# New engine orders, the rounding of 1 + exp on ACT, norm arithmetic on DVE, and padded delta rows in DRAM

### What is the reference?

```python
h = layernorm(x) * (1 + ca) + sa
xc = silu(conv4(h) + conv_b)                    # depthwise, 4 taps
delta = softplus(xc @ Wd.T + bd)
Bm, Cm = xc @ Wb.T, xc @ Wc.T                   # 16 states
H[t] = exp(-exp(log_a) * delta[t]) * H[t-1] + delta[t] * xc[t] * Bm[t]
y[t] = sum over states of H[t] * Cm[t]
x = x + ga * ((y * sigmoid(h @ Wg.T + bg)) @ Wo.T + bo)
h = layernorm(x) * (1 + cb) + sb
weights = softmax over the 2 largest of h @ gate, 0 elsewhere
x = x + gb * sum over e of weights[e] * ((silu(h @ w0[e]) * (h @ w1[e])) @ wo[e])
```

### Which lines change?

It changes five things.

- The lists of all engines are new.
- For chunks 1 to 4 the rounded value (1 + exp) - 1, which the softplus needs, is made by ACT in two passes in place of one GpSimd instruction; the addition and subtraction after it stay on GpSimd.
- In both norms the addition of eps and the product -mean * rstd go from GpSimd (three small instructions) to DVE (two); the power -0.5 stays on GpSimd.
- The rows of the delta scratch in DRAM are 2 * 512 + 128 floats apart, 4,608 bytes in place of 4,096; what is transferred is the same.
- TensorE's loop can take pieces of a kind "fill"; its list has none.

The lists of PE (its first lines) and ACT (whole), and the code:

```diff
     "pe": """
-        norm1:0 proj:0 gate:0 z:0 b:0 c:0 norm1:1 conv:1 gate:1 z:1 c:1 norm1:2 conv:2 sum:0 norm1:3 sum:0 b:1 sum:0
-        z:2 conv:3 sum:0 c:2 attn:0 gate:2 norm1:4 sum:1 norm2:0 z:3 logits:0 sum:1 up:0*2 wT:0 up:0*4 sum:1 b:2
-        lin:0*2 down:0 lin:0 sum:1 down:0 lin:0 up:0 c:3 attn:1 down:0 lin:0 down:0 lin:0 up:0 gate:3 lin:0 down:0*2
-        lin:0 up:0 down:0 lin:0 up:0 lin:0 down:0 norm2:1 down:0 lin:0 up:0 sum:2 logits:1 down:0 lin:0 down:0 lin:0
...
+        norm1:0 z:0 b:0 proj:0 c:0 norm1:1 gate:0 conv:1 z:1 c:1 sum:0 gate:1 norm1:2 sum:0 conv:2 b:1 sum:0 z:2 sum:0
+        attn:0 norm2:0 logits:0 c:2 gate:2 norm1:3 wT:0 sum:1*2 up:0*6 sum:1 lin:0*3 down:0 lin:0 up:0 down:0*3 lin:0
+        up:0*2 lin:0 up:0 down:0 lin:0*3 down:0*2 lin:0 down:0*2 b:2 up:0*2 lin:0 sum:1 up:0*3 attn:1 down:0 lin:0*3
+        up:0 conv:3 norm2:1 z:3 lin:0 logits:1 down:0*4 lin:0 wT:1 down:0 sum:2 up:1*2 down:0 up:1*3 lin:1*2 down:1
...
     "act": """
-        tok1:0 norm1:0 weights:0*4 gate:0 xc:0 z:0 c:0 exp:0 ln:0 tok1:1 norm1:1 tok1:2 conv:1 gate:1 decay:0 z:1
-        decay:0 exp:1 decay:0 ln:1 decay:0 c:1 decay:0 norm1:2 decay:0 tok1:3 decay:0*6 norm1:3 tok1:4 decay:0*4
-        conv:2 decay:1*2 z:2 decay:1 exp:2 decay:1 ln:2 decay:1*2 c:2 decay:1 conv:3 decay:1 tok2:0 decay:1 norm1:4
-        decay:1*2 gate:2 norm2:0 decay:1 z:3 top:0 decay:1 exp:3 decay:1 ln:3 decay:1 up:0*2 wT:0 up:0*2 decay:1
-        decay:2*5 up:0*3 decay:2 c:3 decay:2*2 up:0 gate:3 tok2:1 up:0*2 norm2:1 up:0 decay:2*3 top:1 up:0 conv:4
-        up:0*2 wT:1 up:0 decay:2*2 up:0 up:1*2 yT:0 up:1 decay:2 z:4 decay:2 exp:4 decay:2 ln:4 decay:3 up:1 decay:3*2
-        up:1*2 decay:3 up:1 decay:3*2 up:1 decay:3 up:1 gate:4 tok2:2 up:1*2 decay:3 norm2:2 decay:3*2 up:1*3 top:2
-        decay:3*2 up:1*2 wT:2 up:2 decay:3*2 up:2 yT:1 up:2*2 decay:3 c:4 decay:3 decay:4*2 up:2 decay:4*3 up:2*2
-        decay:4 up:2*2 tok2:3 norm2:3 up:2*3 top:3 up:2*3 wT:3 decay:4 up:2 up:3*2 decay:4*3 yT:2 up:3*2 decay:4*5
-        up:3*2 decay:4 up:3*5 tok2:4 up:3 norm2:4 up:3*2 top:4 up:3*2 wT:4 up:4 yT:3 up:4*15 yT:4""",
+        tok1:0 norm1:0 weights:0 xc:0 z:0 exp:0 ln:0 tok1:1 c:0 norm1:1 weights:0 gate:0 weights:0*2 conv:1 decay:0*2
+        z:1 decay:0*2 exp:1 decay:0*3 tok1:2 decay:0 ln:1 decay:0*5 c:1 gate:1 norm1:2 decay:0*3 conv:2 decay:1 z:2
+        decay:1*3 exp:2 ln:2 tok2:0 norm2:0 decay:1*3 top:0 decay:1 c:2 tok1:3 gate:2 decay:1*2 wT:0 norm1:3 decay:1*3
+        up:0*4 decay:1*2 up:0*6 decay:1 decay:2*2 up:0*5 decay:2*2 up:0 tok2:1 conv:3 norm2:1 z:3 top:1 decay:2 exp:3
+        wT:1 decay:2*4 ln:3 decay:2 up:1*4 yT:0 decay:2*2 tok1:4 up:1*2 decay:2*2 c:3 decay:2 up:1*4 decay:2 decay:3*2
+        gate:3 up:1 decay:3*3 up:1*4 decay:3 tok2:2 decay:3 norm2:2 up:1 top:2 decay:3*5 wT:2 up:2*2 yT:1 up:2*2
+        norm1:4 decay:3*2 conv:4 up:2*2 decay:3*2 z:4 exp:4 ln:4 up:2*5 tok2:3 up:2 norm2:3 gate:4 decay:4*2 top:3
+        decay:4 c:4 up:2*2 decay:4*4 wT:3 decay:4*2 up:2*2 up:3*2 decay:4*4 up:3*2 yT:2 up:3 decay:4*3 up:3*4 tok2:4
+        up:3 norm2:4 top:4 up:3*3 wT:4 up:3*3 up:4*6 yT:3 up:4*10 yT:4""",
...
@@ -187,12 +176,12 @@
         stats = sb("stats", [P, 2, L // P, 6])
         mv1 = sb("mv1", [P, L // P, 2])
         mv2 = sb("mv2", [P, L // P, 2])
-        veps = sb("veps", [P, 2, L // P])
         shift1 = sb("shift1", [P, L // P])
         shift2 = sb("shift2", [P, L // P])
         rstd1 = sb("rstd1", [P, L // P])
         rstd2 = sb("rstd2", [P, L // P])
         mhalf = sb("mhalf", [P, JT])
+        veps = sb("veps", [P, 2, L // P])
         xn1 = sb("xn1", [P, JT, P])
         xn2 = sb("xn2", [P, JT, P])
         zbuf = sb("zbuf", [P, 2, TC])
@@ -245,7 +234,7 @@
             dve_set act_set pe_set pool_set w_hi w_lo mod_ready fold_ready proj_ready proj_taken diag_ready
             act_full act_free dve_full b_full
             aggr1 stat1 veps1 rstd1_ready shift1 xn1_ready biased tap conv_done xc_ready
-            za_ready ze_ready zu_ready t_ready soft_ready zl_ready delta_ready dx_ready
+            za_ready ze_ready one_up zu_ready t_ready soft_ready zl_ready delta_ready dx_ready
             delta_out dx_out
             decayed mixed scanned hc_ready summed yg_ready
             x2_ready aggr2 stat2 veps2 rstd2_ready shift2 xn2_ready h2_hi_ready h2_lo_ready
@@ -405,6 +394,11 @@
                     if c > 0:
                         act.wait_ge(s["delta_ready"], c)
                     nc.scalar.activation(ze[:, 0:w], za[:, 0:w], ACT.Exp, scale=-1.0).then_inc(s["ze_ready"], 1)
+                    if c > 0:
+                        act.wait_ge(s["ze_ready"], c + 1)
+                        nc.scalar.activation(zu[:, 0:w], ze[:, 0:w], ACT.Identity, bias=1.0).then_inc(s["one_up"], 1)
+                        act.wait_ge(s["one_up"], c)
+                        nc.scalar.activation(zu[:, 0:w], zu[:, 0:w], ACT.Identity, bias=-1.0).then_inc(s["zu_ready"], 1)
                     if c == 0:
                         act.wait_ge(s["small_in"], 16)
                         nc.scalar.activation(neg_a[:], small[:, C_LOGA:C_LOGA + NG], ACT.Exp).then_inc(s["act_set"], 1)
@@ -491,6 +485,9 @@
                 dve.wait_ge(s["aggr" + q], TILES[c + 1])
                 for j in tiles:
                     dve.bn_aggr(mv[:, j, :], stats[:, int(q) - 1, j, :]).then_inc(s["stat" + q], 1)
+                own = slice(TILES[c], TILES[c + 1])
+                dve.wait_ge(s["stat" + q], TILES[c + 1])
+                dve.tensor_scalar(veps[:, int(q) - 1, own], mv[:, own, 1], EPS, None, ALU.add).then_inc(s["veps" + q], 1)
 
             setup(dve.memset(zeros[:], 0.0))
             setup(dve.memset(hT[:, 0:PAD], 0.0))
@@ -503,6 +500,13 @@
                 if kind == "stat1":
                     dve.wait_ge(s["x_in" if c else "x0_in"], 16)
                     statistics("1", c, mv1)
+                if kind in ("shift1", "shift2"):
+                    q = kind[5]
+                    mv, rstd, shift = (mv1, rstd1, shift1) if q == "1" else (mv2, rstd2, shift2)
+                    own = slice(TILES[c], TILES[c + 1])
+                    dve.wait_ge(s[f"rstd{q}_ready"], c + 1)
+                    dve.scalar_tensor_tensor(shift[:, own], mv[:, own, 0], -1.0, rstd[:, own], ALU.mult,
+                                             ALU.mult).then_inc(s["shift" + q], 1)
                 if kind == "rep":
                     for rep, col in ((wb_rep, C_WB), (wc_rep, C_WC)):
                         src = small[:, col:col + NS].rearrange("p (n i) -> p n i", i=1).to_broadcast([P, NS, GC])
@@ -640,21 +644,15 @@
                 J = w // P
                 if kind in ("stat1", "stat2"):
                     q = kind[4]
-                    mv, rstd, shift = (mv1, rstd1, shift1) if q == "1" else (mv2, rstd2, shift2)
+                    rstd = rstd1 if q == "1" else rstd2
                     own = slice(TILES[c], TILES[c + 1])
-                    ve = veps[:, int(q) - 1, own]
-                    pool.wait_ge(s["stat" + q], TILES[c + 1])
-                    pool.tensor_scalar(ve, mv[:, own, 1], EPS, None, ALU.add).then_inc(s["veps" + q], 1)
-                    pool.tensor_scalar(shift[:, own], mv[:, own, 0], -1.0, None, ALU.mult).then_inc(s["veps" + q], 1)
                     pool.wait_ge(s["pool_set"], 1)
-                    pool.wait_ge(s["veps" + q], 2 * (c + 1))
-                    pool.tensor_tensor(rstd[:, own], ve, mhalf[:, 0:J], ALU.pow).then_inc(s[f"rstd{q}_ready"], 1)
-                    pool.wait_ge(s[f"rstd{q}_ready"], c + 1)
-                    pool.tensor_tensor(shift[:, own], shift[:, own], rstd[:, own], ALU.mult).then_inc(s["shift" + q], 1)
+                    pool.wait_ge(s["veps" + q], c + 1)
+                    pool.tensor_tensor(rstd[:, own], veps[:, int(q) - 1, own], mhalf[:, 0:J],
+                                       ALU.pow).then_inc(s[f"rstd{q}_ready"], 1)
                 if kind == "sft":
                     pool.wait_ge(s["ze_ready"], c + 1)
                     pool.wait_ge(s["act_free"], evicted(("z", c, 0)))
-                    pool.tensor_scalar(zu[:, 0:w], ze[:, 0:w], 1.0, 1.0, ALU.add, ALU.subtract).then_inc(s["zu_ready"], 1)
                     pool.tensor_tensor(zr[:, 0:w], zr[:, 0:w], ze[:, 0:w], ALU.add).then_inc(s["t_ready"], 1)
                     pool.wait_ge(s["zu_ready"], c + 1)
                     pool.wait_ge(s["t_ready"], c + 1)
@@ -742,11 +740,19 @@
             pe.wait_ge(s["const_in"], 16)
             pe.wait_ge(s["dense_in"], 16)
 
+            next_turn = 0
             for kind, c, k in pieces("pe"):
                 n = c * NG + k
                 w = SZ[c]
                 tiles = range(w // P)
                 piece = (kind, c, k)
+                next_turn = act_turn.get(piece, next_turn - 1) + 1
+                if kind == "fill":
+
+                    if next_turn >= PA:
+                        pe.wait_ge(s["act_free"], evicted(act_order[next_turn - PA]))
```

(46 more changed lines are left out.)

18 lines of the change are left out of this document (13 added, 5 removed).

### What did one profiled run look like?

The page is one execution under the profiler, slowest core; times in us unless marked ns, Lnnn a source line. Parts: engine busy times, 40 slices in busy tenths (PEclk is TensorE's granted clock), DMA queues, the critical chain, the costliest instruction groups (busy, mean ns, idle before and its releaser), DMA issues.

```text
span 314.2 us, 3937 instructions
## 1 busy us (share of the span) xinstructions
PE 250.5 (80%) x935; PEld 139.1 (44%) x935; DVE 204.8 (65%) x413; ACT 203.0 (65%) x317; POOL 184.3 (59%) x226
## 2 busy tenths in 40 slices
...
GB/s 244 386 18 195 174 229 233 240 241 293 155 219 249 252 150 135 208 230 228 242 82 134 155 165 204 269 215 35 0 1 142 233 246 20 0 1 72 98 2 17
DMA packets 17959, 50.37 MB, mean 160 GB/s; under 512 B 2152, under 2 KB 3320, under 8 KB 17552
## 3 DMA queue, kind: packets, MB, share of 16 engines
...
...
## 4 chain that ended last, share of the span: by engine, by line
PE 40%; DMA 20%; issue 12%; ACT 11%; POOL 8%; DVE 5%; SPq 1%; DVEq 0%; POOLq 0%; ACTq 0%
DMA pair<-delta_rows 18%; PE p_dve L837 11%; PE p_out L847 10%; ACT L334 5%; POOL hc L673 4%; PE p_act L828 4%; PE p_act L830 3%; PE p_act L829 3%; DVE h L586 2%; ACT silu_up L456 2%; PE p_act L768 2%; PE p_y L796 2%; POOL zu L657 1%; DMA hid<-in_mod 1%; ACT pair L429 1%
## 5 line engine op out<-in xcount | busy, mean ns | idle before, releaser
L673 POOL TENSOR_TENSOR hc<-h,cb 128x512 f32<-128x512 f32 (+1 forms) x80 | 85.2, 1074 | 31.4 <-DVE h L586 28.1
L628 DVE TENSOR_TENSOR hid<-silu_up,p_dve 128x512 f32<-128x512 f32 (+1 forms) x80 | 45.9, 576 | 62.2 <-PE p_dve L837 38.0
L429 ACT ACTIVATE pair<-pair,neg_a 128x512 f32<-128x512 f32 (+1 forms) x80 | 49.5, 633 | 46.2 <-DMA pair<-delta_rows 46.0
L837 PE MATMUL p_dve<-h2w,w 128*128 128x512 f32 (+1 forms) x160 | 71.6, 537 | 7.7 <-POOL h2w L715 7.7
L586 DVE TENSOR_TENSOR_SCAN h<-pair,h,p_dve 128x512 f32<-128x512 f32 (+1 forms) x64 | 73.2, 1144 | 1.7 <-DVE p_dve L571 0.7
L847 PE MATMUL p_out<-hid,wo 128*128 128x512 f32 (+1 forms) x160 | 70.9, 526 | 0.3
L334 ACT ACT_TABLE_LOAD x53 | 68.0, 1283 | 1.6 <-PEq L893 0.7
L715 POOL TENSOR_TENSOR h2w<-h,wrow 128x512 f32<-128x512 f32 (+1 forms) x40 | 42.3, 1061 | 38.0 <-PE p_dve L837 20.2
L456 ACT ACTIVATE silu_up<-p_act 128x512 f32<-128x512 f32 (+1 forms) x80 | 39.7, 510 | 37.4 <-PE p_act L830 30.8
L571 DVE TENSOR_TENSOR p_dve<-pair,p_b 128x512 f32<-128x512 f32 (+1 forms) x80 | 46.3, 579 | 17.6 <-DMA pair<-delta_rows 11.3
L828 PE MATMUL p_act<-h_hi,w_hi 128*128 128x512 f32 (+1 forms) x80 | 48.2, 602 | 9.1 <-ACT silu_up L456 8.8
...
## 6 DMA issues: line engine op xcount, KB each, us to landing
...
```

The costliest lines, as they stand in the source:

```text
L429: nc.scalar.activation(slot, slot, ACT.Exp, scale=neg_a[:, g:g + 1]).then_inc(s["decayed"], 1)
L628: dve.tensor_tensor(hid[:, n % NU, 0:w], silu_up[:, n % NSU, 0:w], bank_[:, 0:w], ALU.mult).then_inc(s["multiplied"], 1)
L673: pool.tensor_tensor(hc[:, n % NHC, 0:w], h[:, k, 0:w], cb[:, c % 2, 0:w], ALU.mult).then_inc(s["hc_ready"], 1)
L837: pe.matmul(bank_[:, 0:w], w1[:, k * P:(k + 1) * P], h2w[:, e % NHW, 0:w], start=True, stop=True).then_inc(s["dve_full"], 1)
```

### How long did it take before?

| | us |
|---|---|
| median of 3 runs | 314.31 (312.57 to 315.57) |
| the profiled execution: its time | 316.08 |
| its span | 314.2 |
| PE busy in the span | 250.5 (80%) |
| DVE busy | 204.8 (65%) |
| ACT busy | 203.0 (65%) |
| POOL busy | 184.3 (59%) |
| mean granted TensorE clock | 0.911 of full speed |

### What was expected?

It took the delta-row broadcast as the bound up to about 105 us and TensorE from 267 us. Pitch, sooner deltas, table loads, norm work (perhaps 1 us) and order summed to 13 to 15 us: 301 us, range 284 to 314.

### Did it help?

Faster: a run takes 8.5% less time than it did.

| | before | after |
|---|---|---|
| median, us | 314.48 (312.57 to 315.57) | 287.44 (286.56 to 288.49) |
| ratio | | 0.9148, 95% interval 0.9093 to 0.9202 |
| span of the profiled execution, us | 314.2 | 285.5 |
| PE busy in the span, us | 250.5 | 240.0 |
| PE idle in the span, us | 63.7 | 45.5 |

The kernel is 27 us faster. The number of matmuls is the same (935), so the 28.7 us between the two spans split without a rest: PE is idle 18.2 us less, and the same work keeps it busy 10.5 us less, because more of it runs at the full granted clock. The kernel before was timed anew beside each later set of runs (medians from 310.92 to 313.6 us). The traced execution of the kernel before was a slow one (316.08 us, with its granted clock among the lower ones), so the two traces may differ by a few microseconds more than fast executions do, which the ratios with their intervals compare.

A forecast was written before the change was run, and what follows sets the result against it.

The forecast's parts named there:

- The order: In the engines' lists: first chunk's routing ahead of the later norms feeds TensorE earlier and lifts its clock; 1 to 2 us.
- The sum: All priced gains of the change added together: 13 to 15 us, giving a predicted time of 301 us.
- The sooner deltas: Rounding moved from GpSimd to ACT: each large chunk's delta about 1.9 us sooner, two on the chain; 4 us.
- The pitch: Delta rows in DRAM: a 512-byte gap helps only if rows 4,096 bytes apart collide; 5 to 6 us if rate rises a tenth.
- The broadcast's share of the chain, 57 us: Broadcast of the delta rows, awaited up to about 105 us: 18% of 314 us in the chain of waits.
- The table loads: On ACT: some 45 loads instead of 53 save 10 us of its time, a fifth, 2 us, on the chain.
- The way to a slower time: Strictly ordered lists fitted to arrivals that don't come make TensorE wait behind bunched products: 320 us; slower given 0.13.

### Why was the prediction right in its direction and half in its size?

**The main cause is the order of the pieces, all engines' lists together.** With the new lists alone, rounding and norm arithmetic on GpSimd and 4,096-byte rows as before, the kernel took 287.17 us beside 311.04 of the kernel before (ratio 0.9285, interval 0.9211 to 0.9358). The whole change took 287.44 us (0.9148, 0.9093 to 0.9202). By the ratios the lists give 7.2 of the 8.5 per cent. The rest, 1.4 per cent or some 4 us between two sets of runs, is left for the other parts; the moved arithmetic inside the new lists, timed in one set, gave 2.1 us.

**How the order makes it.** The first chunk's routing and expert products come ahead of the front work of later chunks: the first product with w1 starts at 79.7 instead of 97.5 us, while the convolution of the fourth chunk goes from 53.9 to 98.9 us and that of the fifth from 123.4 to 172.5, in between products. Between 80 and 105 us PE then works 23.6 of 25 us at the full granted clock, where it worked 17.8 at 0.65. Over the span it idles 18.2 us less, half of that after 105 us, and the same matmuls keep it busy 10.5 us less at the higher clock. When the store of the first chunk's routing weights and its broadcasts were put back in SyncE's new list, so that the first product started at 92.4 us, the kernel took 307.75 us; PE's waits for those weights added up to 18.7 us. When the new order was kept only up to about 108 us, that product started at 82.4 us and the kernel still took 314.20 us beside 312.94 of the kernel before: the front work that had been put off was done at once behind the cut, and the second chunk's weights left 12 us later than under the new lists, behind the fourth chunk's stores. So in these runs an early start was needed, and a place for the put-off work between later products as well.

**The order was priced at 1 to 2 us.** This is the step that failed. The forecast saw the mechanism (routing first, PE fed sooner, a higher clock) and gave it one of the smallest terms of its sum; it measured 22 to 24 us, by the ratio or by the medians. The windows of before showed what there was to win: between 50 and 105 us PE worked 34.8 of 55 us at a clock of 0.64 to 0.80, and idled 20. The new order took 6 of those 20 us; the rest of its gain is the clock, and idle time outside that stretch. The forecast read the windows only as a sign that the broadcast was the limit, and priced the other parts by their share in the chain of waits, without asking whether they would let the expert products start sooner.

**The range held by its width.** The sum was 13 to 15 us and the change brought 27. Of the sum, 12 to 13 us were put on parts that aren't the main cause. That 287.44 us lies between 284 and 314 is owed to 30 us of range, not to the sum.

**The sooner deltas were priced at 4 us.** The price of the instruction was right: two passes of 0.63 us beside GpSimd's addition instead of 1.94, and a chain from exponent to last step of 3.4 us instead of 5.3. Its effect wasn't. With the moved arithmetic alone in the old lists the deltas of the second and third chunk came about 2 us later, and the kernel took 315.43 us beside 311.04. The second chunk's shift, put on DVE behind other work, came 2.0 us later than on GpSimd, and the delta stood behind a scan in DVE's list when its inputs were ready. What the instruction won on the chain was not kept, because the next piece of the list didn't come sooner.

**The pitch was priced at 5 to 6 us if it raised the rate by a tenth.** It didn't: between 50 and 67 us, with the transfer engines full, 4,608 bytes gave 233 GB/s, and 4,096 bytes gave 239 in the kernel before and 247 with the new lists alone. The changed kernel with 4,096-byte rows took 285.03 us. The page of the Trainium skill "DMA: Bandwidth & Descriptors", in its section "Latency and other measured facts", tells of copies that slow down as rows lie larger powers of two apart, from 512 KiB to 8 MiB, and of 4 KiB of padding that restores them. No run here shows that: at 4 KiB these transfers lose nothing that the gap of 512 bytes gives back.

**The broadcast's share of the chain, 57 us, went without more speed.** At no higher rate ACT's wait for it fell from 46.0 to 10.1 us; what a faster broadcast would bring no run shows. But the wait isn't the cause by itself either: in the old lists with only ACT's decays moved back it fell to 13.6 us and the kernel took 344.99 us beside 310.92, since the scans came late instead.

**The table loads were priced at 2 us for 8.** Their count and length were right, 45 of 1.283 us. By themselves they aren't the gain: the changed kernel with the first chunk's store of routing weights put back in SyncE's list has 45 too and took 307.75 us. The page "ScalarE: Activation LUTs" of the Trainium skill, in its section "What ACT_TABLE_LOAD costs", gives about 1,283 ns for the load, as the rows here, and about 2.66 us with a drain. The second figure doesn't show here: in the trace after, the activation before a load ends at 65.60 us, the load starts at 65.62 and the next activation at 66.91, so a switch takes 1.3 us.

**The way to a slower time** was that lists executed strictly in order, fitted to arrivals that don't come, make PE wait, at 320 us. The whole set of lists escaped it; parts of it moved alone did not. Moving the first chunk's routing forward in the old lists gave 323.88 us beside 313.6, with the fourth chunk's delta put off as well 331.46, and ACT's decays sooner in the new lists 462.21 beside 310.92.

**What stays open.** Which moves in the lists carry the gain can't be told from these single groups, since each broke the fit with the lists that stayed. No run put the pieces of the arithmetic at good places in the old lists, so a gain of some microseconds from it there isn't excluded. How the expert pieces of the later chunks gain is read from their start times and PE's idle time alone; no run moved them by themselves.
